# A static list scheduler with other table durations, another order of loads, other turns, and last groups of 7, 5 and 2 chunks

### What is the reference?

```python
def ffn(x):                       # E = 8 experts, top 2, hidden 256
    logits = einsum('btd,de->bte', x, Wr) + br
    topv, topi = top_k(logits, 2)
    sel_mask = one_hot(topi, E).sum(-2) > 0
    gates = softmax(where(sel_mask, logits, neg_inf))
    h = relu(einsum('btd,edh->bteh', x, W1) + b1)
    return einsum('bte,bteh,ehd->btd', gates, h, W2) + einsum('bte,ed->btd', gates, b2)

def attn(x):                      # 16 heads of 8, causal, with a decay by distance
    Q, K, V = (split_heads(x @ W.T + b) for each)
    scores = Q K^T / sqrt(8), masked to -inf above the diagonal, minus the distance
    return merge(softmax(scores) @ V) @ Wo.T + bo

x = x + 0.5 * ffn(layernorm(x))
x = x + attn(layernorm(x))
x = x + 0.5 * ffn(layernorm(x))
```

### What does the change do?

The durations in `PARTS` of seven kinds of transfer become longer. The `load_x` steps get a turn that rises with the chunk instead of -100, and the other early loads get -80. Wave 1's dense chunk has its turn by being dense. The sorted groups of wave 2 are 7, 5 and 2 chunks instead of 6, 5 and 3 (the same sum of tiles, 77). Seven of the nine offsets in `DUE` change. In `after`, statistics over several chunks need every one of their loads. `begin` keeps what it has worked out; the lines left out below number the tiles by a dictionary. No instruction of any step changes.

```diff
--- before.py
+++ after.py
@@ -36,7 +36,7 @@
 
 
 DENSE = ((1, 0), (2, 14), (2, 15))
-GROUPS = ((1, 1, (3, 4, 8)), (2, 0, (6, 5, 3)))
+GROUPS = ((1, 1, (3, 4, 8)), (2, 0, (7, 5, 2)))
 WAVE = tuple(w for w, _, sizes in GROUPS for _ in sizes)
 SIZE = tuple(n for _, _, sizes in GROUPS for n in sizes)
 NG = len(SIZE)
@@ -62,18 +62,18 @@
 
 
 PARTS = {
-    "load_x": (("sp", 0.6), ("dma", 4.0)), "load_rest": (("sp", 1.8), ("dma", 3.0)), "load_rows": (("sp", 2.4), ("dma", 3.0)),
+    "load_x": (("sp", 0.6), ("dma", 5.0)), "load_rest": (("sp", 1.8), ("dma", 4.0)), "load_rows": (("sp", 2.4), ("dma", 7.0)),
     "ln_stats": (("dve", 2.0),), "ln_rstd": (("pool", 1.05),), "ln_apply": (("dve", 1.4),), "seed": (("pool", 1.3),),
     "transpose_x": (("pe", 0.75), ("act", 0.65)), "split_x": (("dve", 1.15),),
     "route": (("pe", 1.0), ("dve", 0.2)), "gate": (("dve", 2.5), ("act", 0.25)), "gate_end": (("dve", 0.8),),
     "prefix": (("pe", 0.4), ("dve", 1.2)), "scatter": (("pool", 2.55), ("dma", 2.2)),
-    "table": (("dve", 2.6),), "tails": (("sp", 6.5), ("dma", 2.2)),
-    "tile_load": (("sp", 1.3), ("dma", 2.2)), "tile_x": (("pe", 0.45), ("act", 0.4)),
+    "table": (("dve", 2.6),), "tails": (("sp", 6.5), ("dma", 2.8)),
+    "tile_load": (("sp", 1.3), ("dma", 3.0)), "tile_x": (("pe", 0.45), ("act", 0.4)),
     "tile_up": (("pe", 1.0), ("act", 0.95)), "tile_down": (("pe", 1.05), ("dve", 0.45)), "tile_store": (("sp", 0.55), ("dma", 2.2)),
     "find": (("dve", 0.85),), "gather": (("pool", 2.55), ("dma", 2.2)), "combine": (("dve", 2.8),), "store": (("sp", 0.6),),
     "project_q": (("pe", 1.25), ("act", 0.6), ("dve", 0.7)), "split_q": (("act", 0.55), ("dve", 0.72)),
     "project_k": (("pe", 1.25), ("act", 0.6), ("dve", 0.7)), "split_k": (("act", 0.55), ("dve", 0.72)),
-    "project_v": (("pe", 1.0), ("dve", 1.15)), "bounce_out": (("sp", 3.6), ("dma", 3.0)), "bounce_in": (("sp", 2.2), ("dma", 4.0)),
+    "project_v": (("pe", 1.0), ("dve", 1.15)), "bounce_out": (("sp", 3.6), ("dma", 5.0)), "bounce_in": (("sp", 2.2), ("dma", 10.0)),
     "score_max": (("pe", 0.62), ("dve", 0.96)), "split_max": (("dve", 1.4),), "send_max": (("pe", 0.4), ("act", 0.55)),
     "post_max": (("sp", 3.3), ("dma", 2.2)), "score_exp": (("pe", 0.62), ("act", 0.82)), "pv": (("pe", 1.55),),
     "take_pv": (("act", 0.6),), "normalise": (("pe", 0.65), ("dve", 0.55)), "transpose_o": (("pe", 0.65), ("act", 0.65)),
@@ -82,7 +82,7 @@
 SHARED = ("normalise", "transpose_o", "project_o", "transpose_x", "route", "prefix", "send_max",
           "project_q", "project_k", "project_v")
 
-DUE = {"prepare": 80.3, "route_1": 124.5, "next_1": 0.0, "route_2": 19.5, "tiles_1": 30.7, "tiles_2": 0.0, "gather_1": 28.3, "gather_2": 18.2, "maxima": 33.9}
+DUE = {"prepare": 22.9, "route_1": 124.5, "next_1": 0.0, "route_2": 0.9, "tiles_1": 42.1, "tiles_2": 43.9, "gather_1": 0.0, "gather_2": 108.0, "maxima": 53.1}
 REACH, SLACK = 0.25, 0.05
 STATS_1 = ((0, 1), (1, 3), (4, 4), (8, 8))
 
@@ -90,14 +90,16 @@
 def turn_of(s):
 
     kind = s[0]
-    if kind in ("load_x", "load_rest", "load_rows"):
-        return -100.0
+    if kind == "load_x":
+        return 16.0 * s[1] - 160.0
+    if kind in ("load_rest", "load_rows"):
+        return -80.0
     if kind in ("ln_stats", "ln_rstd", "ln_apply", "transpose_x", "route", "gate", "gate_end", "prefix", "scatter"):
         w, c = s[1], s[2]
         if w == 0:
             return 16 * c - DUE["prepare"]
         if w == 1:
-            return -90.0 if c == 0 else 16 * FIRST_OF[GROUP_OF[1, c]] - DUE["route_1"] + DUE["next_1"] * (c - FIRST_OF[GROUP_OF[1, c]])
+            return -90.0 if (1, c) in DENSE else 16 * FIRST_OF[GROUP_OF[1, c]] - DUE["route_1"] + DUE["next_1"] * (c - FIRST_OF[GROUP_OF[1, c]])
         return 16 * c + DUE["route_2"]
     if kind in ("table", "tails", "tile_load", "tile_x", "tile_up", "tile_down", "tile_store"):
         g = s[1]
@@ -159,6 +161,7 @@
 
 
     ended, free = {}, {e: 0.0 for e in ("pe", "dve", "act", "pool", "sp")}
+    known, missing, number = {}, {}, {}
     seq, shared, tiles, banks, used, routed, found = [], [0.0], [], [], {}, [], []
     rows = chains()
     at = [0] * len(rows)
@@ -179,7 +182,7 @@
             if w == 0:
                 need.append(combined(1, c))
             if w == 1:
-                need.append((("load_x", c + s[3] - 1), "dma") if c >= 4 else None)
+                need += [(("load_x", k), "dma") for k in range(max(c, 4), c + s[3])]
             if w == 2:
                 need.append((("project_o", c), "dve"))
         elif kind == "ln_rstd":
...
@@ -374,14 +377,23 @@
         return ended.get(("tile_down",) + tiles[used[b]], {"dve": 1e9})["dve"]
 
     def begin(s):
-        need = after(s)
-        if need is None:
-            return None
-        t = free[PARTS[s[0]][0][0]]
-        for other, part in need:
-            if other not in ended:
+        engine = PARTS[s[0]][0][0]
+        if s not in known:
+            if s in missing and missing[s] not in ended:
                 return None
-            t = max(t, ended[other][part] + (REACH if part != PARTS[s[0]][0][0] else 0.0))
+            need = after(s)
+            if need is None:
+                return None
+            t = 0.0
+            for other, part in need:
+                if other not in ended:
+                    missing[s] = other
+                    return None
+                t = max(t, ended[other][part] + (REACH if part != engine else 0.0))
+            if s[0] in ("ln_apply", "tile_load", "tile_x", "tile_up", "find"):
+                return max(t, free[engine])
+            known[s] = t
+        t = max(known[s], free[engine])
         return max(t, shared[0] + REACH) if s[0] in SHARED else t
 
     while True:
...
```

More of the change, by code:

```diff
@@ L253, in after @@
             g, t = s[1:]
-            if (g, t) not in tiles:
+            if (g, t) not in number:
                 return None
-            m = tiles.index((g, t))
+            m = number[g, t]
             if kind in ("tile_x", "tile_up"):
@@ L418, in schedule @@
         if s[0] == "tile_load":
+            number[s[1:]] = len(tiles)
             tiles.append(s[1:])
@@ L422, in schedule @@
             banks.append(bank)
-            used[bank] = tiles.index(s[1:])
+            used[bank] = number[s[1:]]
         seq.append(s)
     assert all(at[r] == len(row) for r, row in enumerate(rows)), [row[at[r]] for r, row in enumerate(rows) if at[r] < len(row)]
-    number = {tile: m for m, tile in enumerate(tiles)}
     return [(s[0], number[s[1:]]) if s[0].startswith("tile_") else s for s in seq], tiles, banks
```

### What does the profiler show before the change?

The page is one execution under the profiler, slowest core; times in us unless marked ns, Lnnn a source line. Parts: engine busy times, 40 slices in busy tenths (PEclk is TensorE's granted clock), DMA queues, the critical chain, the costliest instruction groups (busy, mean ns, idle before and its releaser), DMA issues.

```text
span 1298.8 us, 29284 instructions
## 1 busy us (share of the span) xinstructions
PE 1016.4 (78%) x10327; PEld 763.7 (59%) x10327; DVE 832.3 (64%) x3027; ACT 550.3 (42%) x1083; POOL 519.4 (40%) x527
## 2 busy tenths in 40 slices
PE   2678779796977999886679876788678789678887
PEld 1567567663755767664457654455347566356776
DVE  5487567685856887667455656888476345763255
ACT  1224237252542665634434434344345445443433
POOL 2355557536352142128513407632550222750042
PEclk9979899895988999987988887788668889788999
DMA  8656965747488756531797756260516984325874
GB/s 200 152 177 190 259 202 173 216 133 184 140 207 202 202 175 159 135 104 49 203 223 204 223 124 154 70 139 21 129 53 172 274 209 119 96 64 169 228 209 140
DMA packets 159157, 210.38 MB, mean 162 GB/s; under 512 B 22532, under 2 KB 120068, under 8 KB 157956
## 3 DMA queue, kind: packets, MB, share of 16 engines
q1 hardware_dynamic: 144164, 178.08, 52.4%
q0 software_dynamic: 14848, 30.44, 8.1%
HBM read 142.37 MB, written 72.35 MB: 165 GB/s over the span
## 4 chain that ended last, share of the span: by engine, by line
PE 37%; DMA 19%; issue 13%; SPq 10%; DVE 9%; POOL 8%; ACT 3%; POOLq 0%; ACTq 0%; DVEq 0%
PE tile_ps L1315 9%; PE tile_ps L1307 7%; DMA k_st<-zk 6%; POOL yg L810 5%; DMA xs_sb<-xs 5%; PE o_ps L1409 4%; DVE mx_raw L1210 3%; PE score_ps L1369 3%; POOL xs L796 2%; PE score_ps L1270 2%; ACT hid L843 2%; DMA yg<-ys,y_slots 2%; SPq L688 2%; DMA zk<-k_part 2%; DMA wt<-wall_dram 2%
## 5 line engine op out<-in xcount | busy, mean ns | idle before, releaser
L1210 DVE TENSOR_REDUCE mx_raw<-score_ps 128x6 f32<-128x768 f32 x256 | 244.3, 954 | 142.1 <-PE score_ps L1270 140.3
L796 POOL DMA_INDIRECT xs<-xn_r,slots x232 | 227.4, 980 | 245.4 <-DVE slots L1064 181.5
L810 POOL DMA_INDIRECT yg<-ys,y_slots x232 | 223.9, 965 | 202.1 <-DVE y_slots L1126 135.5
L852 ACT ACTIVATE prob<-score_ps 128x768 f32<-128x768 f32 x256 | 207.5, 811 | 197.8 <-PE score_ps L1270 185.0
L843 ACT ACTIVATE hid<-tile_ps,wt 128x256 f32<-128x256 f32 x344 | 144.5, 471 | 232.7 <-PE tile_ps L1307 231.6
L1315 PE MATMUL tile_ps<-wt,hid 128*128 128x128 f32 x1376 | 204.0, 295 | 16.1 <-ACT hid L843 12.8
L1315 PEld LDWEIGHTS tile_ps<-wt,hid 128*128 128x128 f32 x1376 | 178.4, 202 | 36.8 <-ACT hid L843 28.7
L1307 PE MATMUL tile_ps<-xf,wt 128*128 128x256 f32 x596 | 166.7, 406 | 2.9 <-DMA wt<-wall_dram 1.9
L1369 PE MATMUL score_ps<-k_st,q_st 52*128 52x128 bf16 (+1 forms) x1024 | 93.5, 264 | 90.2 <-DMA k_st<-zk 47.7
L1136 DVE TENSOR_TENSOR y_sb<-tile_ps,wt 128x256 f32<-128x256 f32 x172 | 72.5, 422 | 103.6 <-PE tile_ps L1315 99.8
L1409 PE MATMUL o_ps<-prob,v_st 128*9 128x256 f32 (+1 forms) x2048 | 122.1, 390 | 8.4 <-ACT prob L852 8.1
(11 more groups left out here) (144 smaller groups left out, 1460.1 us busy)
## 6 DMA issues: line engine op xcount, KB each, us to landing
wt<-wall_dram SPq DMA_DIRECT2D x206, 321.0 KB
xs_sb<-xs SPq DMA_DIRECT2D x158, 128.0 KB
ys<-y_sb SPq DMA_DIRECT2D x158, 128.0 KB
q_st<-zq SPq DMA_DIRECT2D x32, 384.0 KB, 7.1
k_st<-zk SPq DMA_DIRECT2D x32, 384.0 KB, 10.8
xs<-zeros_dram SPq DMA_DIRECT2D x54, 128.0 KB, 2.6
zq<-q_part SPq DMA_DIRECT2D x16, 384.0 KB
zk<-k_part SPq DMA_DIRECT2D x16, 384.0 KB
```

The source lines that it names most:

```text
L796: nc.gpsimd.indirect_dma_start(out=xs[g], out_offset=bass.IndirectOffsetOnAxis(ap=slots[:, n % R_BUFS, a * TT + tt:a * TT + tt + 1], axis= ...
L810: nc.gpsimd.indirect_dma_start(out=yg[:, n % 2, a, tt, :], out_offset=None, in_=ys[g], in_offset=bass.IndirectOffsetOnAxis(ap=y_slots[:, n ...
L852: nc.scalar.activation(prob[:, h:h + 2, b, :, :].rearrange("p h s n -> p h (s n)"), score_ps[:, 2:4, 0:3 * P], ACT.Exp).then_inc(exp_done, 1)
L1210: nc.vector.tensor_reduce(out=mx_raw[:, b, pair, :, :], in_=score_ps[:, 0:2, 0:3 * P].rearrange("p a (s n) -> p a s n", n=P), op=ALU.max, ...
```

### How long did it take before?

| | before |
|---|---|
| time, median of 3 runs | 1300.62 us |
| the profiled execution's own time | 1300.55 us |
| its span | 1298.8 us |
| PE (TensorE matmul) busy | 1016.4 us, 78% |
| DVE (VectorE) busy | 832.3 us, 64% |
| ACT (ScalarE) busy | 550.3 us, 42% |
| POOL (GpSimd) busy | 519.4 us, 40% |
| DMA packets of q1, share of 16 engines | 52.4% |
| chain that ended last: PE / DMA / issue / SPq | 37% / 19% / 13% / 10% |

### What did the forecast say?

The prediction took steps ordered for transfers shorter than the real ones to bound the kernel more than an engine. It summed 1300.6 - 20 (waits) - 12 (end) = 1268.6 us and predicted 1268 us, range 1238 to 1303 us.

### What happened to the run time?

The kernel now needs 5.2% less time.

The kernel after took 1231.26 us (median of 4 runs, 1225.14 to 1237.23), the kernel before 1300.90 us beside it. The ratio is 0.948, with a 95% interval of 0.941 to 0.954: 5.2% faster, some 68 us. In the profiled executions the span fell from 1298.8 to 1231.2 us, by 67.6 us.

The account below looks back on a forecast made before the run.

Parts of the forecast that it names:

- An order made for transfers shorter than the real ones bounds the kernel: Where the change acts: steps ordered for too short transfers bind more than an engine; Q and K load 4.0 us, trace 10.8.
- No instruction is removed, so the gain can only be idle time: Whole kernel: the change removes no instruction, so any time gained must be idle time.
- Of the waits for sorted rows and for K, 99.6 us together, a third goes, 33 us: TensorE's waits for sorted rows (51.9 us) and K of a chunk (47.7 us): a third expected to go, 33 us.
- Other waits and a lower granted clock take 13 us of it back: TensorE: part of the 33 us returns as other waits and a lower clock in a denser stream, leaving 20 us net.
- the first term: TensorE's waits for sorted rows and K: 33 us expected to go, 20 us net counted as gain.
- The tail gives 12 us, as the work only moves ahead: End after the last scatter: four tiles fewer, 14 us, eight gathers fewer, 10 us; 12 of 24 us counted, as work moves.
- the price of 3.5 us a tile: End of the kernel, from 1180.5 to about 1247 us: 3.5 us a tile, so four tiles fewer make 14 us.
- The middle group's later gathers lengthen the end, 1318 us: Behind the last scatter: 56 gathers, 70 us, against 15 tiles, 53 us; end 17 us longer; chance of over 1% slower 0.10.

### Why was the prediction right in its direction and wrong in its size?

The forecast was 1268 us, with a range down to 1238; measured were 1231.3 us. The direction held, and the gain was 70 us where 32 were counted. Three steps failed. The end was given 12 us, on the belief that the last group's tiles stay behind the attention, and it gave 45.8 us. The 13 us that other waits and the clock were to take back were not taken. And the new offsets had no term, though with them alone put back the whole gain is gone.

**The main cause.** The kernel is faster because its fixed order now leaves room for the round trip of Q and K through DRAM, and because the offsets of the turns that go with this order put the last scatters of wave 2 (the second mixture of experts), and with the new groups its last sorted tiles too, beside the attention. With the two durations of the round trip put back alone (10.0 to 4.0 us for the read, 5.0 to 3.0 for the write) the kernel took 1302.6 us and TensorE's wait for K rose from 9.7 to 74.6 us: the whole gain was gone. With the offsets put back alone it took 1293.2 us, and the stretch behind the last exponential was 135.5 us instead of 82.7. Both together, and nothing else, on the kernel before gave 1254.8 us, 41 us of gain; all seven new durations without the new offsets gave 1300.4 us, none. The remaining 24 us (1254.8 to 1231.3) came with the groups, the early loads' turns and the other five durations, which interact: the groups put back alone cost 13 us, the other five durations 29 us.

**"An order made for transfers shorter than the real ones bounds the kernel": right, as one of two parts.** It was read from TensorE's 47.7 us of wait for K beside a transfer of 10.8 us that the scheduler had at 4.0. The other part is the offsets: with them put back, TensorE waited only 0.9 us for K and the kernel still took 1293.2 us.

**"No instruction is removed, so the gain can only be idle time": wrong.** Of the 67.6 us by which the profiled span fell, 48.8 were idle time and 18.8 busy time of the same matmuls.

**"Of the waits for sorted rows and for K, 99.6 us together, a third goes, 33 us": mis-sized and misplaced.** The two fell by 43.9 us (to 46.0 and 9.7), nearly all of it at K: 38.0 us. Why the rows' wait hardly moved stays open. Their entry in the table grew only from 2.2 to 3.0 us, and pieces of the chain of up to 12.5 us are such loads in the kernel before; but with this entry and four others put back, that wait was 38.5 us and not longer, and with the round trip's two durations put back it was 13.4 us.

**"Other waits and a lower granted clock take 13 us of it back": failed in sign.** TensorE's idle time fell by 48.8 us, so what idle time it had beside these two waits fell too, by 5 us. The clock rose, from a mean of 0.880 to 0.902, and with it TensorE's busy time for the same 10327 matmuls fell by 18.8 us. The trace of the kernel before had it (a stretch, then its length, busy us and count of PE, PEld, DVE, ACT and POOL, granted clock, DMA share, GB/s):

```profile
400.00:500.00 100.00, 87.60 (x1089) 65.42 (x1087) 75.91 (x210) 53.20 (x100) 22.15 (x22) 0.97 0.73 184
900.00:1000.00 100.00, 74.42 (x867) 49.80 (x863) 65.25 (x247) 43.82 (x73) 38.99 (x39) 0.76 0.40 103
```

Where TensorE was busy 87.6% its clock was 0.97, and where it was busy 74.4%, 0.76. The Trainium skill says the same in "TensorE: Matmul & The Clock Gate", Part 1: "the default state is throttled, and activity releases the throttle". The traces of the two kernels agree: idle time and busy time fell together. With 33 us of waits and 19 us of busy time instead of 20 us net, the first term alone would have been 52 us.

That the stretch ahead of the last exponential shrank by 21.8 us, near the 20 us of this term, is luck: its idle time fell by 32.4 us, and its busy time grew by 10.7 us with the tiles it took in.

**"The tail gives 12 us, as the work only moves ahead": the step that failed most.** The stretch behind the last exponential shrank by 45.8 us with 11 tiles fewer in it, and the stretch ahead of it shrank too, by 21.8 us, though it took those tiles in. They went into idle time: TensorE idled 258.4 us there before and 226.0 us after. I had counted only the four tiles and eight gathers that the last group loses, as if its other 15 tiles stayed behind the attention, and then halved that for being moved. In the kernel before all 19 tiles of that group ran behind the last exponential; in the kernel after only four of its 15 finished there, and here the moved work was not half lost. Nor was the price of 3.5 us a tile that of a sorted tile: in the stretch it was read from, TensorE finished six dense tiles beside the 19. The group size alone is no explanation: with the groups alone put back, the 47 tiles and a tail of 122.4 us came back, but the time rose by only 13 us, since the last exponential ended 25.9 us sooner. The offsets, which the forecast had priced at nothing, were worth 62 us.

**"The middle group's later gathers lengthen the end, 1318 us": didn't happen.** The last group's scatter was over at 1055.3 us, not at 1167, so the 40 gathers of five chunks ran from 1100.6 to 1152.6 us beside the last sorted tiles. Only the last three of them and the 16 gathers of the last group (1166.1 to 1186.9 us) lay behind the last exponential, with dense work for TensorE beside them.

**What stays open.** Gains of single parts don't add up here: the two durations, the offsets, the other five and the groups cost 71, 62, 29 and 13 us when put back, 175 us for a gain of 70 (by the ratios to the kernel before on the same chip 75, 68, 36 and 15 us). Putting back two durations (1302.6 us) was even worse than all seven (1288.5 us). A difference of 10 to 15 us between two such orders has no single cause that these runs name, and which of the seven changed offsets carry the 62 us is known only for the turn of wave 2's tiles, with 20 us. The offsets alone on the kernel before, and the early loads' turns alone, were not run.

### What carries over to other kernels?

In an order fixed before the run, a transfer's entry must be its time from issue to landing beside the other traffic, and the first entry to mend is the one on which the critical engine waits most: here 4.0 us stood for 10.8, and this entry and the one of the write beside it decided some 71 us. Tie-breaking offsets belong to a table, so change and measure the two together. Here the new durations alone gave nothing (1300.4 us), the new offsets, groups and load turns with the old durations gave 0.6% (1288.5 us), and two of the durations with the offsets gave 3.2%. When work moves, count where it will stand and not only how much of it there is. When you price a denser stream on TensorE, add the clock: here idle time taken away gave back part of the busy time too.

### What did the runs show of the hardware?

One transfer of the load of K back from DRAM took 10.8 us in the median from issue to landing in the kernel before (384 KB, one of four for Q and K of a chunk, issued within some 2 us), and seven pieces of its chain, of 10.8 to 14.2 us, are such loads. The Trainium skill's "DMA: Bandwidth & Descriptors", section "Anatomy of one DMA — SWDGE (gpsimd) path", fits 2.0 us plus the bytes over 436 GB/s for a transfer from GpSimd's queue, which would be an estimate of 2.9 us for 384 KB and 5.6 us for all four. These loads from SyncE's queue, beside other traffic, took about twice the latter, so the fit doesn't hold for them, and the measurement decides.

The granted clock, a mean between its levels of 1.2 GHz (0.5) and 2.4 GHz (1.0), followed TensorE's busy time, if loosely. With the old offsets in the kernel after it was busy 64.1 of the 100 us from 600 to 700 us and was granted a mean of 0.69, and 95.8 us from 400 to 500 us at 1.00 (stretches, columns as above):

```profile
400.00:500.00 100.00, 95.79 (x1260) 70.69 (x1259) 82.85 (x250) 63.42 (x114) 32.23 (x33) 1.00 0.73 188
...
600.00:700.00 100.00, 64.06 (x518) 42.87 (x519) 64.83 (x213) 31.11 (x54) 44.11 (x43) 0.69 0.66 166
```

From 600 to 700 us the kernel after was granted 0.88 with 70.9 us busy, more than in the stretch of the kernel before that was busy 74.4 us at 0.76, so the busy share alone doesn't tell the clock. For the kernel with the old offsets the busy time of the same 10327 matmuls was 1032.1 us, 34.5 us more than in the kernel after, so over half of the 60.5 us that its span is longer is slower matmuls and not waiting. Its mean clock was 0.859 to 0.872 in all ten executions, and 0.902 to 0.914 in the four of the kernel after.
